# Third attention of a four-layer transformer kernel: query features in full blocks of 128

## The chip, the cores and the metric

One core of a Trainium2 chip runs the whole program. The metric is the device time of one execution in microseconds (us), the median of several runs. The engines are TensorE (PE, matmuls; PEld is its weight load), VectorE (DVE), ScalarE (ACT), GpSimd (POOL) and SyncE (SP, which starts DMAs). They run side by side and meet at semaphores.

## The reference

Four layers, each an attention over a context and a feed-forward part, with a layer norm ahead and the residual added behind. 16 sequences of 128 rows, model width 256. The change is in the third attention only:

```python
q_hk  = (x @ Wq.T)                     # 16 heads of 128
q_big = einsum('bshk,hkq->bshq', q_hk, w_kc_q)      # 192 features a head
q_big = q_big * cos_q + rotate_half(q_big) * sin_q  # turned by the row's position
kv_r  = rope(kv_c)
q_r = einsum('bshq,hqr->bhsr', q_big, W_qr)         # 64
k_r = einsum('bld,hdr->bhlr', kv_r, W_kr)
attn = softmax(einsum('bhsr,bhlr->bhsl', q_r, k_r))
ctx_c = einsum('bhsl,bld->bhsd', attn, kv_r)        # 64 a head
out = (ctx_c through w_kc_kv).reshape(...) @ Wo.T
```

`rotate_half` puts the second 96 of the 192 features, with a minus, in the place of the first 96, and the first in the place of the second.

## The kernel before

A sequence is a tile: 16 tiles, all fp32. Activations stay on the chip. The third attention is `latent_attn(2)`, with `rotary_tiles` for its tiles.

The setup (lines 1014 to 1073) folds weights once. PE multiplies W_qr and W_kr of each head into `dm` (L1028: 2 halves of 96 features x 16 heads), then w_kc_kv and Wo into `bf` (L1034), then Wq and w_kc_q into `af` (L1056), in 16 rounds of two heads. ACT copies each result from PSUM to SBUF (L1062, L1064, L1073). An fp32 matmul is two instructions on PE; a transpose is one.

The tiles: in iteration p, the first half of tile p's work is woven with the second half of tile p-1's. The 16 heads of tile p go through eight groups of two:

- `queries(p, g)` (PE, L1351): features of two heads as 2 halves x 96 rows x 128 columns into bank 4 or 5. Four matmuls per half, of 96 output features each.
- `turn(n)` (DVE, L1268, L1269): two products with the cosine and sine tables. It waits for the group's queries, and for POOL to be done with the buffer's last use.
- `rotate(n)` (POOL, L1245): adds the products of opposite halves.
- `rotated(p, g)` (PE, L1361): multiplies the turned features by `dm`, head 0 of the group to output rows 0-63 and head 1 to rows 64-127 of bank 6 or 7. It runs two groups behind the queries.
- `keys` (ACT, L1310): copies bank 6 after group 3 and bank 7 after group 7 to `rT`, then PE computes the scores (L1086) at the iteration's end.

Tile p-1's second half: DVE's row maxima `largest_dve` (L518), ACT's exponentials `exps_act` (L559), DVE's reciprocals `inverse_dve` (L523), POOL's shares `shares_pool` (L553), PE's transposes `turn` (L1369), ACT's copies (L1302), PE's `values` (L1092), ACT's `contexts` (L1306), PE's `project` (L1097), DVE's addition to X (L1291). Four blocks of four heads each. The layer norm of tile p+1 (`stats_dve`, `root_pool`, `normal_dve`, PE's `rows` L1338, ACT's `columns` L1298) is woven in too. Each engine follows an order written out by hand, and PE's queries wait for DVE's turning of two groups before.

Of the kernel before, what the change touches and what calls it, by code (L numbers as in the profile page):

```python
# [13 lines left out]
P = 128  # L14
# [3 lines left out]
H = 16  # L18
# [17 lines left out]
def const_layout():  # L36

    at, off = {}, 0
    for name, n in (("ident", P), ("ones", P), ("group", P), ("below", P), ("causal", P), ("pair", 2),
                    ("cosk", DC), ("sink", DC), ("cosq", 2 * P), ("sinq", 2 * P), ("digits", 4 * DIGITS), ("first", E2)):  # L40
        at[name] = (off, n)
        off += n
    return at, off
# [11 lines left out]
def place_values():  # L55

    at, n = place_layout()
    c = np.zeros((P, n), np.float32)
    r = np.arange(P)
    for name, v in (("under", r[:, None] < r[None, :]), ("later", np.arange(TILES * E2)[None, :] % TILES > 0), ("full", P * np.arange(TILES)[None, :]),  # L60
                    ("block", P * np.arange(48)[None, :]), ("index", np.arange(48)[None, :]), ("tile", np.arange(2 * TILES)[None, :] % TILES), ("slot", r[None, :]), ("part", r[:, None])):
        o, w = at[name]
        c[:, o:o + w] = v
    return c


def const_values():
# [27 lines left out]
    s, k = table(2 * HQ)  # L95
    put("cosq", np.concatenate([k.T[:HQ], k.T[HQ:]], 1), HQ)

    put("sinq", np.concatenate([s.T[HQ:], -s.T[:HQ]], 1), HQ)

# [53 lines left out]
def build(nc, ins, out, xrows, yrows):  # L153
    ctx = ExitStack()
    with ctx:
# [829 lines left out]
        def latent_attn(layer):  # L985
# [3 lines left out]
            S = sems(f"a{layer}", PIPE + " wr wv wkq wq f fs r rTs ql qp qs q rl rh")  # L989
            rot = layer == 2  # L990
            A = Arena()
            bf = A.take(8 * D)
            af = A.take(KC * H * 2 * HQ if rot else KC * H * DC)
# [3 lines left out]
            if rot:  # L997
                kq = A.take(H * 2 * HQ).rearrange("p (h q) -> p h q", h=H)
            else:
                kq = A.take(2 * H * P, HQ).rearrange("p (c h k) -> p c h k", c=2, h=H)  # L1000
# [8 lines left out]
            with nc.Block() as block:  # L1009
                @block.sync  # L1010
                def _(sp):

                    n = str(layer)
                    sp.dma_start(qr[0], ins[f"w{n}qr"][:, 0:8 * 2 * HQ]).then_inc(S["wr"], 16)
                    sp.dma_start(qr[1], ins[f"w{n}qr"][:, 8 * 2 * HQ:]).then_inc(S["wr"], 16)
                    sp.dma_start(kr, ins[f"w{n}kr"]).then_inc(S["wr"], 16)
                    sp.dma_start(kv, ins[f"w{n}kv"]).then_inc(S["wv"], 16)
                    sp.dma_start(wo, ins[f"w{n}o"]).then_inc(S["wv"], 16)
                    sp.dma_start(kq, ins[f"w{n}kq"]).then_inc(S["wkq"], 16)
                    sp.dma_start(wq, ins[f"w{n}q"]).then_inc(S["wq"], 16)  # L1020

                @block.tensor
                def _(pe):
# [13 lines left out]
                    if not rot:  # L1037
                        pe.wait_ge(S["fs"], 2)
                        for h in range(H):
                            for c in range(2):  # L1040
                                t = pe.matmul(ps[:, h // 8, (h % 8) * DC:(h % 8 + 1) * DC], kq[:, c, h, :], dm[:, c, h, :], start=(c == 0), stop=(c == 1))
                        t.then_inc(S["f"], 1)
                        pe.wait_ge(S["fs"], 3)
                        pe.wait_ge(S["wq"], 16)
                        for c in range(KC):
                            for h in range(H):
                                t = pe.matmul(ps[:, 4 + 2 * c + h // 8, (h % 8) * DC:(h % 8 + 1) * DC], wq[:, h, c * P:(c + 1) * P], mh[:, h, :], start=True, stop=True)
                        t.then_inc(S["f"], 1)
                    else:
                        pe.wait_ge(S["wq"], 16)  # L1050
                        for q in range(KC * H // 2):
                            c, h2 = q // (H // 2), 2 * (q % (H // 2))

                            pe.wait_ge(S["fs"], 1 if q < 4 else 2 if q < 8 else q - 5)
                            for k in range(2):
                                t = pe.matmul(ps[:, q % 8, k * 2 * HQ:(k + 1) * 2 * HQ], wq[:, h2 + k, c * P:(c + 1) * P], kq[:, h2 + k, :], start=True, stop=True)  # L1056
                            t.then_inc(S["f"], 1)

                @block.scalar
                def _(act):  # L1060
# [4 lines left out]
                    if not rot:  # L1065
                        act.wait_ge(S["f"], 3)
                        act.activation(mh, ps[:, 0:2, :].rearrange("p b (h d) -> p (b h) d", d=DC), ACT.Copy).then_inc(S["fs"], 1)
                        act.wait_ge(S["f"], 4)
                        act.activation(af.rearrange("p (b n) -> p b n", b=4), ps[:, 4:8, :], ACT.Copy).then_inc(S["fs"], 1)
                    else:  # L1070
                        for q in range(KC * H // 2):
                            act.wait_ge(S["f"], 3 + q)
                            act.activation(af[:, q * 4 * HQ:(q + 1) * 4 * HQ], ps[:, q % 8, 0:4 * HQ], ACT.Copy).then_inc(S["fs"], 1)  # L1073

            A.at = keep
            if rot:
                rotary_tiles(S, A, af, bf, dm)
            else:
                latent_tiles(S, af, bf)
# [152 lines left out]
        def rotary_tiles(S, A, af, bf, dm):  # L1232
            qc, qs, qr = (A.take(2 * 4 * P, HQ).rearrange("p (z f k s) -> p z f k s", z=2, f=2, k=2) for _ in range(3))
            XN = [xnT[:, :, :], A.take(KC * P).rearrange("p (c s) -> p c s", c=KC)]
            G8 = H // 2
            with nc.Block() as block:
                @block.gpsimd
                def _(pool):
# [9 lines left out]
                    for p in range(TILES + 1):  # L1248
                        for g in range(G8):
                            if p < TILES:  # L1250
                                rotate(G8 * p + g)
                            if p and g < 4:
                                shares_pool(pool, S, 4 * (p - 1) + g)
                            if g == 4 and p + 1 < TILES:
# [3 lines left out]
                def _(dve):  # L1258
                    def tab(name):
                        return const(name, HQ).rearrange("p (f a s) -> p f a s", f=2, a=1).to_broadcast([HQ, 2, 2, P])  # L1260

                    def turn(n):
                        u = n % 2
                        q = ps[0:HQ, 4 + u, :].rearrange("p (f k s) -> p f k s", f=2, k=2)
# [3 lines left out]
                        dve.tensor_tensor(qc[:, u, :, :, :], q, tab("cosq"), ALU.mult)  # L1268
                        dve.tensor_tensor(qs[:, u, :, :, :], q, tab("sinq"), ALU.mult).then_inc(S["qp"], 1)  # L1269
# [3 lines left out]
                    for p in range(TILES + 1):  # L1273
                        if p:
                            largest_dve(dve, S, 4 * p - 4)
                            largest_dve(dve, S, 4 * p - 3)
                        for g in range(G8):
                            if p < TILES:
                                turn(G8 * p + g)
                            if p and g < 4:  # L1280
                                inverse_dve(dve, S, 4 * p - 4 + g)
                            if p and g == 0:
                                largest_dve(dve, S, 4 * p - 2)
                                largest_dve(dve, S, 4 * p - 1)
                            if g == 4 and p + 1 < TILES:
                                stats_dve(dve, S, p + 1, 1.0)
                            if g == 5 and p + 1 < TILES:
# [7 lines left out]
                def _(act):  # L1295
                    def columns(k):
                        act.wait_ge(S["xT"], k + 1)
                        act.activation(XN[k % 2], ps[:, 6, 0:D].rearrange("p (c s) -> p c s", c=KC), ACT.Copy).then_inc(S["xnT"], 1)  # L1298
# [9 lines left out]
                    def keys(k, a):  # L1308
                        act.wait_ge(S["r"], G8 * k + 4 * a + 4)
                        act.activation(rT[:, 4 * a:4 * a + 4, :], four(6 + a), ACT.Copy).then_inc(S["rTs"], 1)  # L1310

                    columns(0)
                    for p in range(TILES + 1):
# [7 lines left out]
                        if p < TILES:  # L1321
                            keys(p, 0)
                        if p:
# [4 lines left out]
                        if p < TILES:  # L1328
                            keys(p, 1)

                @block.tensor
                def _(pe):
                    def rows(k):
                        pe.wait_ge(S["xn"], k + 1)
                        if k:
                            pe.wait_ge(S["rTs"], 2 * k - 1)
                        for c in range(KC):
                            t = pe.transpose(ps[:, 6, c * P:(c + 1) * P], xn[:, c * P:(c + 1) * P], ident)  # L1338
                        t.then_inc(S["xT"], 1)

                    def queries(p, g):
                        n = G8 * p + g
# [4 lines left out]
                        for f in range(2):  # L1347
                            for k in range(2):
                                for c in range(KC):
                                    o = (c * H + 2 * g + k) * 2 * HQ + f * HQ  # L1350
                                    t = pe.matmul(ps[0:HQ, 4 + g % 2, (2 * f + k) * P:(2 * f + k + 1) * P], af[:, o:o + HQ], XN[p % 2][:, c, :], start=(c == 0), stop=(c == KC - 1))  # L1351
                        t.then_inc(S["ql"], 1)

                    def rotated(p, g):
                        n = G8 * p + g
                        if p and g == 4:
                            pe.wait_ge(S["rTs"], 2 * p)
                        for f in range(2):
                            pe.wait_ge(S["qs"], 2 * n + f + 1)
                            for k in range(2):  # L1360
                                t = pe.matmul(ps[DC * k:DC * k + DC, 6 + g // 4, (g % 4) * P:(g % 4 + 1) * P], dm[:, f, 2 * g + k, :],  # L1361
# [1199 lines left out]
```

## Time and profile before

| | |
|---|---|
| median of 3 runs | 2309.06 us (2308.62 to 2309.45) |
| the profiled execution | 2312.87 us, its span 2310.9 us |
| PE busy | 1861.4 us, 81% |
| DVE busy | 1324.8 us, 57% |
| POOL busy | 769.0 us, 33% |
| ACT busy | 733.1 us, 32% |
| tiles of the third attention | from 1161 to 1640 us of the span |

The span runs from the first to the last instruction. Busy time of PE is from the starts of matmuls to their modelled ends; they are pipelined, so the distance from one start to the next says more than a duration. The clock column is the TensorE clock that was granted, as a share of 2.4 GHz.

### The profile page before, as it was taken

What the parts mean: (1) busy time and instruction counts of PE and PEld (TensorE: products, weight loads), DVE (VectorE), ACT (ScalarE), POOL (GpSimd) and SP (SyncE); (2) the same over time, 40 slices, a digit from 0 to 9 for tenths busy, and PEclk for the clock granted to TensorE, in tenths of its full rate; (3) what the DMA queues carried; (4) which work ended last, traced back from release to release, by engine and by line L of the source; (5) the groups of instructions that cost most, each with busy time, mean ns of one, the idle gap of its engine ahead of it and who ended that gap; (6) DMA issues with size and microseconds to landing.
All of it is one profiled execution on the core that took longest, in us unless ns stands there. A gap on an engine that the chain in (4) does not pass through costs nothing. (4 is left out here: it accounts for less than half of the span.)

```text
span 2310.9 us, 32470 instructions
## 1 busy us (share of the span) xinstructions
PE 1861.4 (81%) x11341; PEld 1245.0 (54%) x11341; DVE 1324.8 (57%) x2744; ACT 733.1 (32%) x2760; POOL 769.0 (33%) x774
## 2 busy tenths in 40 slices
PE   6988989876899933333599999999789979997595
PEld 4653333326777711111478888888545546665472
DVE  4767999991455556777244444444455225565534
ACT  4762212210455511111223333333211115563240
POOL 3653454540233320000045555555100003332345
PEclk7999999986899965555599999999699978997697
DMA  5000000004000010000300000000100000004253
GB/s 210 2 2 1 0 0 0 0 0 128 1 1 1 1 40 0 0 0 0 128 1 1 2 1 1 2 1 2 56 1 0 1 22 1 1 1 159 67 140 118
DMA packets 20736, 63.20 MB, mean 27 GB/s; under 512 B 4700, under 2 KB 13084, under 8 KB 18260
## 3 DMA queue, kind: packets, MB, share of 16 engines
q1 hardware_dynamic: 16228, 49.41, 6.0%
q0 software_dynamic: 4368, 11.93, 2.1%
q8 instruction: 87, 1.43, 0.3%
q14 instruction: 53, 0.43, 0.1%
HBM read 50.95 MB, written 10.35 MB: 27 GB/s over the span
## 5 line engine op out<-in xcount | busy, mean ns | idle before, releaser
L559 ACT ACTIVATE prb<-ps,nmx 128x128 f32<-128x128 f32 x1024 | 362.2, 377 | 102.6 <-DVE nmx L518 102.2
L553 POOL TENSOR_TENSOR prb<-prb,rden 128x512 f32<-128x512 f32 x256 | 266.4, 1041 | 355.0 <-DVE rden L523 355.0
L1245 POOL TENSOR_TENSOR arena<-arena 96x256 f32<-96x256 f32 x256 | 181.0, 726 | 211.5 <-DVE arena L1269 210.8
L559 ACT ACTIVATION_READ_ACCUMULATOR prb<-ps,nmx 128x1 f32 x1024 | 221.7, 216 | 0.0
L527 DVE COPY prT<-ps 128x512 f32<-128x512 f32 x192 | 130.7, 681 | 128.1 <-PE ps L573 126.7
L518 DVE TENSOR_REDUCE nmx<-ps 128x4 f32<-128x512 f32 x256 | 171.1, 680 | 35.1 <-PE ps L1086 33.9
L1268 DVE TENSOR_TENSOR arena<-ps,C 96x512 f32<-96x512 f32 x128 | 87.3, 682 | 162.6 <-PE ps L1351 162.6
L846 PE MATMUL ps<-arena 128*128 128x512 f32 x256 | 132.5, 641 | 26.0 <-DVE X L964 22.1
L573 PE MATMUL ps<-C,prb 128*128 128x128 f32 x768 | 124.8, 287 | 22.9 <-POOL prb L553 12.2
L846 PE MATMUL ps<-arena,xnT 128*128 128x512 f32 x256 | 131.6, 638 | 14.5 <-DVE X L964 10.7
L1919 PE MATMUL ps<-arena 128*128 128x512 f32 x256 | 121.7, 620 | 4.7 <-DVE arena L2056 4.2
L1351 PE MATMUL ps<-xnT,arena 128*96 128x128 f32 x1024 | 122.8, 276 | 0.5 <-ACT xnT L1298 0.5
L1351 PE MATMUL ps<-arena 128*96 128x128 f32 x1024 | 120.9, 274 | 0.0
L1097 PE MATMUL ps<-arena,cT 128*128 128x256 f32 x512 | 120.8, 384 | 0.0
L1351 PEld LDWEIGHTS ps<-xnT,arena 128*96 128x96 f32 x1024 | 115.5, 165 | 7.9 <-DVE arena L1269 5.7
L1351 PEld LDWEIGHTS ps<-arena 128*96 128x96 f32 x1024 | 113.9, 163 | 8.3 <-DVE arena L1269 7.3
L573 PEld LDWEIGHTS ps<-C,prb 128*128 128x128 f32 x768 | 88.0, 145 | 54.1 <-POOL prb L553 34.0
L237 POOL TENSOR_TENSOR rstd<-vr,mhalf 128x1 f32<-128x1 f32 x32 | 30.4, 949 | 257.9 <-DVE vr L229 247.9
L1097 PEld LDWEIGHTS ps<-arena,cT 128*128 128x128 f32 x512 | 94.1, 191 | 16.0 <-issue 5.0
L821 POOL TENSOR_TENSOR arena<-arena 128x2048 f32<-128x2048 f32 x16 | 73.6, 4602 | 73.3 <-DVE arena L974 73.3
L1601 PE MATMUL ps<-arena 128*128 128x128 bf16 x32 | 6.3, 301 | 100.7 <-DVE arena L1450 100.7
L1269 DVE TENSOR_TENSOR arena<-ps,C 96x512 f32<-96x512 f32 x128 | 86.7, 677 | 0.0
(332 smaller groups left out, 3526.2 us busy)
## 6 DMA issues: line engine op xcount, KB each, us to landing
y_rows<-prb SPq DMA_DIRECT2D x47, 128.0 KB, 1.7
arena<-in_ctx_pairs SPq DMA_DIRECT2D x4, 1024.0 KB, 7.9
arena<-in_w3gu SPq DMA_DIRECT2D x1, 4096.0 KB, 14.5
X<-in_x SPq DMA_DIRECT2D x1, 2048.0 KB, 9.8
arena<-in_w0r SPq DMA_DIRECT2D x1, 2048.0 KB, 14.6
arena<-in_w0e SPq DMA_DIRECT2D x1, 2048.0 KB, 18.9
arena<-in_w1o SPq DMA_DIRECT2D x1, 2048.0 KB, 12.6
arena<-in_w1q SPq DMA_DIRECT2D x1, 2048.0 KB, 23.2
```

Of the source, the lines that this page charges most:

```text
L518: dve.tensor_reduce(nmx[:, heads(b)], four(b), AX.X, ALU.max, negate=True).then_inc(S["mx"], 1)
L527: dve.tensor_copy(prT[:, heads(g % 4), :], four(4)).then_inc(S["prTs"], 1)
L553: pool.tensor_tensor(PR[k % 2][:, heads(b), :], PR[k % 2][:, heads(b), :], cols(rden[:, heads(b)], P), ALU.mult).then_inc(S["nrm"], 1)
L559: t = act.activation(PR[k % 2][:, h, :], ps[:, b, (h % 4) * P:(h % 4 + 1) * P], ACT.Exp, bias=nmx[:, h:h + 1], accum_out=sums[:, h:h + 1])
L573: t = pe.transpose(ps[:, 4, h * P:(h + 1) * P], PR[k % 2][:, 4 * b + h, :], ident)
L846: pe.matmul(ps[:, bank + q, :], xTs[u][:, c, :], w[:, (c * 4 + q) * 512:(c * 4 + q + 1) * 512], start=(c == 0), stop=False)
L1097: t = pe.matmul(ps[:, bank, 0:D], cT[:, c * P:(c + 1) * P], w[:, c * D:(c + 1) * D], start=(c == 0), stop=(c == 7))
L1245: pool.tensor_tensor(qr[:, u, f, :, :], qc[:, u, f, :, :], qs[:, u, 1 - f, :, :], ALU.add).then_inc(S["qs"], 1)
L1268: dve.tensor_tensor(qc[:, u, :, :, :], q, tab("cosq"), ALU.mult)
L1269: dve.tensor_tensor(qs[:, u, :, :, :], q, tab("sinq"), ALU.mult).then_inc(S["qp"], 1)
L1351: t = pe.matmul(ps[0:HQ, 4 + g % 2, (2 * f + k) * P:(2 * f + k + 1) * P], af[:, o:o + HQ], XN[p % 2][:, c, :], start=(c == 0), stop=(c == ...
L1919: t = pe.matmul(ps[:, z + j, :], wt[:, c * 1024 + f:c * 1024 + f + P], x[c], start=(c == 0), stop=(c == KC - 1))
```

## The change

The heads' 192 features are cut otherwise. In a half of 96 features, the first 64 and the last 32 are separated. Four heads (`i`) make three blocks of 128 rows: block 0 holds the first 64 features of heads 0 and 1, block 1 those of heads 2 and 3, block 2 the last 32 of all four. Two blocks make a group; the groups go (0, 1), (2, 2 of the next four heads), (0, 1 of the next four), so six groups a tile instead of eight, and a group has blocks of one kind. The table of turns follows the new cut and is loaded in the setup.

`rotated` multiplies the parts of a block: two of 64 rows by 64 columns for blocks 0 and 1, each 2 halves, on diagonal quarters of the array (block 1 on the other diagonal), and four of 32 rows by 64 columns for block 2. Blocks 0 and 1 write banks 6 and 7; block 2's four parts write the four halves of both banks and are added there.

The setup's fold of W_qr and W_kr makes 64 matmuls of 64 rows, alternately 64 and 32 columns of weights, instead of 32 of 96 columns. ACT copies each `af` round in two instructions.

Orders: the next tile's first queries run ahead of the scores; DVE takes four maxima and the first reciprocal behind the first turning, the other three reciprocals behind the second; POOL takes the first shares behind the first addition and the other three behind the second; both copies of the keys wait for all six groups; the rows of the next tile are transposed in bank 3.

```diff
+            def seat(h):
+                i, j = divmod(h, 4)
+                return i, j // 2, j % 2 if j < 2 else 3 - j
...
+                    for f in range(2):
+                        for h in range(H):
+                            i, pp, v = seat(h)
+                            q = wqr[h // 8][:, h % 8, f * HQ:(f + 1) * HQ]
+                            m, r = 2 * i + pp, 64 * pp + 32 * v
+                            pe.matmul(ps[DC * v:DC * v + DC, f, m * DC:(m + 1) * DC], q[:, 0:64], kr[:, h, :], start=True, stop=True)
+                            t = pe.matmul(ps[r:r + 32, 2, (4 * f + i) * DC:(4 * f + i + 1) * DC], q[:, 64:HQ], kr[:, h, :], start=True, stop=True)
...
+                        act.activation(afv[:, c, :, i, pp, :].rearrange("p f (v j) -> p v f j", v=2), both[:, :, :, 0:64], ACT.Copy).then_inc(S["fs"], 1)
+                        act.activation(afv[:, c, :, i, 2, 64 * pp:64 * pp + 64].rearrange("p f (v j) -> p v f j", v=2), both[:, :, :, 64:HQ], ACT.Copy).then_inc(S["fs"], 1)
...
+            G6 = NB // 2
+            def blocks(g):
+                i = 2 * (g // 3)
+                return (((i, 0), (i, 1)), ((i, 2), (i + 1, 2)), ((i + 1, 0), (i + 1, 1)))[g % 3]
...
+                            if p and g == 0:
+                                shares_pool(pool, S, 4 * p - 4)
+                            if p and g == 1:
+                                for b in range(1, 4):
+                                    shares_pool(pool, S, 4 * p - 4 + b)
...
+                            if p and g == 0:
+                                for b in range(4):
+                                    largest_dve(dve, S, 4 * p - 4 + b)
+                                inverse_dve(dve, S, 4 * p - 4)
+                            if p and g == 1:
+                                for b in range(1, 4):
+                                    inverse_dve(dve, S, 4 * p - 4 + b)
...
-                                    t = pe.matmul(ps[0:HQ, 4 + g % 2, (2 * f + k) * P:(2 * f + k + 1) * P], af[:, o:o + HQ], XN[p % 2][:, c, :], start=(c == 0), stop=(c == KC - 1))
+                                    t = pe.matmul(ps[:, 4 + g % 2, (2 * f + k) * P:(2 * f + k + 1) * P], af[:, o:o + P], XN[p % 2][:, c, :], start=(c == 0), stop=(c == KC - 1))
...
-                        for f in range(2):
-                            pe.wait_ge(S["qs"], 2 * n + f + 1)
-                            for k in range(2):
-                                t = pe.matmul(ps[DC * k:DC * k + DC, 6 + g // 4, (g % 4) * P:(g % 4 + 1) * P], dm[:, f, 2 * g + k, :],
-                                              qr[:, g % 2, f, k, :], start=(f == 0), stop=(f == 1))
+                        pe.wait_ge(S["qs"], 2 * n + 2)
+                        for k in range(2):
+                            i, b = blocks(g)[k]
+                            early = (b == 2) == (i % 2 == 1)
+                            s = slice(i * P, (i + 1) * P)
+                            for f in range(2):
+                                x = qr[:, g % 2, f, k, :]
+                                if b < 2:
+                                    for v in range(2):
+                                        r = DC * (v if b == 0 else 1 - v)
+                                        t = pe.matmul(ps[r:r + DC, 6 + b, s], da[DC * v:DC * v + DC, f, 2 * i + b, :], x[DC * v:DC * v + DC, :], start=(early and f == 0), stop=(not early and f == 1))
+                                else:
+                                    for v in range(4):
+                                        r = DC * (v % 2 if v < 2 else 3 - v)
+                                        t = pe.matmul(ps[r:r + DC, 6 + v // 2, s], db[32 * v:32 * v + 32, f, i, :], x[32 * v:32 * v + 32, :], start=(early and f == 0), stop=(not early and f == 1))
...
+                                if g == 2:
+                                    turn(4 * p - 4)
+                                if g == 3:
+                                    turn(4 * p - 3)
+                                    turn(4 * p - 2)
                                 if g == 4:
                                     values(p - 1, 0)
+                                    turn(4 * p - 1)
+                                if g == 5:
                                     values(p - 1, 1)
                                     project(p - 1, 0)
...
+                        if p < TILES:
+                            rotated(p, G6 - 2)
+                            rotated(p, G6 - 1)
                         if p:
                             project(p - 1, 1)
+                        if p + 1 < TILES:
+                            queries(p + 1, 0)
                         if p < TILES:
                             scores(p, 0)
                             scores(p, 1)
```

## Rows read from the trace of the kernel before

**Rows 1.** Page, part 2: TensorE and its clock in 40 slices of the span.

```profile
PE   6988989876899933333599999999789979997595
PEclk7999999986899965555599999999699978997697
```

**Rows 2.** Busy time by stretch: from:to, length, then each engine, granted clock, DMA share, GB/s.

```profile
1131.60:1142.00 10.40, 10.40 (x64) 10.30 (x64) 0.00 (x0) 0.00 (x0) 0.00 (x0) 0.50 1.01 433
...
1147.00:1158.00 11.00, 10.66 (x66) 10.36 (x64) 0.00 (x0) 9.12 (x17) 0.00 (x0) 1.00 0.00 0
...
1212.70:1619.60 406.90, 406.90 (x3724) 343.82 (x3726) 199.18 (x402) 149.91 (x573) 219.22 (x293) 1.00 0.01 1
```

**Rows 3.** Timeline of TensorE over one tile: start, length (us), line, shape (rows*columns of weights).

```profile
1273.76 5.48 PE L1351 MATMUL ps<-xnT,arena 128*96 128x128 f32 x48
1279.17 0.66 PE L1361 MATMUL ps<-arena 96*64 96x128 f32 x8
1279.76 0.66 PE L1369 MATMUL ps<-C,prb 128*128 128x128 f32 x4
1280.25 1.91 PE L1351 MATMUL ps<-xnT,arena 128*96 128x128 f32 x16
1282.09 0.66 PE L1361 MATMUL ps<-arena 96*64 96x128 f32 x8
...
1292.03 0.66 PE L1361 MATMUL ps<-arena 96*64 96x128 f32 x8
1292.52 1.03 PE L1092 MATMUL ps<-prT,KVA 128*64 128x512 f32 x4
...
1299.83 1.09 PE L1361 MATMUL ps<-arena 96*64 96x128 f32 x16
1300.86 2.06 PE L1086 MATMUL ps<-KVT,rT 64*128 64x128 f32 x32
1302.84 0.68 PE L1351 MATMUL ps<-arena 128*96 128x128 f32 x4
```

**Rows 4.** Groups by line, 1300 to 1500 us: busy us, mean ns; idle before, releaser.

```profile
L1245 POOL TENSOR_TENSOR arena<-arena 96x256 f32<-96x256 f32 x110 | 77.8, 726 | 91.5 <-DVE arena L1269 91.2
L1351 PE MATMUL ps<-arena 128*96 128x128 f32 x512 | 60.4, 274 | 0.0
...
L559 ACT ACTIVATE prb<-ps,nmx 128x128 f32<-128x128 f32 x112 | 39.4, 377 | 16.6 <-DVE nmx L518 16.6
L1268 DVE TENSOR_TENSOR arena<-ps,C 96x512 f32<-96x512 f32 x56 | 38.2, 682 | 70.4 <-PE ps L1351 70.4
...
L553 POOL TENSOR_TENSOR prb<-prb,rden 128x512 f32<-128x512 f32 x28 | 29.0, 1037 | 0.0
...
L1302 ACT ACTIVATE prT<-ps 128x512 f32<-128x512 f32 x28 | 17.0, 606 | 31.8 <-PE ps L1369 31.8
```

**Rows 5.** Timeline of TensorE in the second attention, whose query weights are 128 columns wide.

```profile
644.59 1.95 PE L1177 MATMUL ps<-xnT,arena 128*128 128x128 f32 x16
646.37 0.60 PE L573 MATMUL ps<-C,prb 128*128 128x128 f32 x4
```

**Rows 6.** Timeline of the third attention's setup, TensorE and ScalarE.

```profile
1131.59 2.82 PE L1028 MATMUL ps<-kfold,prb 64*96 64x64 f32 x16 [11.71 <-DMA kfold<-in_w2kr]
...
1142.02 5.05 PE L1034 MATMUL ps<-arena 128*64 128x256 f32 x32
...
1146.99 10.67 PE L1056 MATMUL ps<-arena 128*128 128x192 f32 x64
...
1151.19 0.49 ACT L1073 ACTIVATE arena<-ps 128x384 f32<-128x384 f32 x1 [0.16 <-PE ps L1056]
```

**Rows 7.** Timeline of TensorE in the fourth attention, where the granted clock is 0.50.

```profile
1904.15 2.08 PE L2196 MATMUL ps<-xnT,arena 128*128 128x128 f32 x8
1906.15 2.07 PE L2185 MATMUL ps<-arena 64*128 64x128 f32 x8
1908.15 0.47 PE L573 MATMUL ps<-C,prb 128*128 128x128 f32 x1
```

More of the change, by code:

```diff
@@ L1036, in _ @@
                     pe.wait_ge(S["wkq"], 16)
-                    if not rot:
-                        pe.wait_ge(S["fs"], 2)
-                        for h in range(H):
[L1040 to L1054, printed above, removed]
-                            for k in range(2):
-                                t = pe.matmul(ps[:, q % 8, k * 2 * HQ:(k + 1) * 2 * HQ], wq[:, h2 + k, c * P:(c + 1) * P], kq[:, h2 + k, :], start=True, stop=True)
-                            t.then_inc(S["f"], 1)
+                    pe.wait_ge(S["fs"], 2)
+                    for h in range(H):
+                        for c in range(2):
+                            t = pe.matmul(ps[:, h // 8, (h % 8) * DC:(h % 8 + 1) * DC], kq[:, c, h, :], dm[:, c, h, :], start=(c == 0), stop=(c == 1))
+                    t.then_inc(S["f"], 1)
+                    pe.wait_ge(S["fs"], 3)
+                    pe.wait_ge(S["wq"], 16)
+                    for c in range(KC):
+                        for h in range(H):
+                            t = pe.matmul(ps[:, 4 + 2 * c + h // 8, (h % 8) * DC:(h % 8 + 1) * DC], wq[:, h, c * P:(c + 1) * P], mh[:, h, :], start=True, stop=True)
+                    t.then_inc(S["f"], 1)
                 @block.scalar
@@ L1064, in _ @@
                     act.activation(bf.rearrange("p (b n) -> p b n", b=4), ps[:, 4:8, :], ACT.Copy).then_inc(S["fs"], 1)
[L1065 to L1073, printed above, removed]
+                    act.wait_ge(S["f"], 3)
+                    act.activation(mh, ps[:, 0:2, :].rearrange("p b (h d) -> p (b h) d", d=DC), ACT.Copy).then_inc(S["fs"], 1)
+                    act.wait_ge(S["f"], 4)
+                    act.activation(af.rearrange("p (b n) -> p b n", b=4), ps[:, 4:8, :], ACT.Copy).then_inc(S["fs"], 1)
             A.at = keep
[L1076 to L1079, printed above, removed]
+            latent_tiles(S, af, bf)
         def latent_scores_pe(pe, k, a):
@@ L1248, in _ @@
                     for p in range(TILES + 1):
-                        for g in range(G8):
+                        for g in range(G6):
                             if p < TILES:
[L1251 to L1254, printed above, removed]
+                                rotate(G6 * p + g)
+                            if p and g == 0:
[3 more added lines that the diff above has]
+                                    shares_pool(pool, S, 4 * p - 4 + b)
+                            if g == 3 and p + 1 < TILES:
                                 root_pool(pool, S, p + 1)
@@ L1328, in _ @@
                         if p < TILES:
+                            keys(p, 0)
                             keys(p, 1)
@@ L1390, in scores @@
                                 pe.wait_ge(S["xo"], k)
+                        if a:
+                            pe.wait_ge(S["xnT"], min(k + 2, TILES))
                         latent_scores_pe(pe, k, a).then_inc(S["sc"], 1)
                     rows(0)
+                    queries(0, 0)
                     for p in range(TILES + 1):
-                        for g in range(G8):
+                        for g in range(1, G6):
                             if p < TILES:
```

177 lines of the change are left out of this document (113 added, 64 removed).

## The prediction, made before the changed kernel ran

> **What bounds the kernel now.** I began with the busy shares and the 40 slices [rows 1]: TensorE (PE) is the busiest engine, and slices 21 to 28, in which the third attention lies, show it at 9 in PE and 9 in PEclk. Next the busy time by stretch [rows 2]. From 1212.7 to 1619.6 us, fourteen tiles, PE is busy for 406.90 of 406.90 us at a granted clock of 1.00, while VectorE (DVE) has 199 and GpSimd (POOL) 219 us. So a tile costs 406.9 / 14 = 29.06 us, and it is PE's program order that sets it. Only PE instructions count there; what DVE, ScalarE (ACT) and POOL gain is worth nothing while their results come in time. Then I read one tile of PE in order of time [rows 3], from start to start, since the durations overlap. Last the setup ahead of the tiles [rows 6], which the change also rewrites: PE is busy all through it, at clock 0.50 (1.2 GHz) until 1142 us and at 1.00 (2.4 GHz) from 1147 [rows 2].
>
> **One tile before** [rows 3]. An fp32 matmul is two instructions on PE. The query groups (line 1351, eight of 16 instructions) take 5.41 (1273.76 to 1279.17, three of them), four times 1.84 (1280.25 to 1282.09) and once 1.91: 14.68 us. The turned features (L1361, eight groups of 8) take 0.59 (1279.17 to 1279.76) or a little less each and 1.03 for the last two together: 4.46 us. The rest (turned shares, values, rows, projection, scores) is 29.08 - 14.68 - 4.46 = 9.94 us and stays, 1302.84 - 1273.76 being the whole.
> Two rates matter; one instruction lasts 0.27 [rows 4]. Full-width instructions start (1.91 - 0.27) / 15 = 0.109 us apart. The L1361 instructions go alternately to column halves 0-63 and 64-127, and 16 of them start (1.09 - 0.27) / 15 = 0.055 us apart: two tiles of the array work at once. L1086, alternating row halves, has (2.06 - 0.27) / 31 = 0.058. A group of 8 at 0.055 would be 0.44 and takes 0.59, so going from the full array to a part and back costs 0.15 us a group at the high clock.
>
> **Part 1, queries.** Instead of 64 matmuls of 96 output features, 48 of 128: 96 instructions instead of 128. Weights of 128 columns are in a row of the second attention: (1.95 - 0.27) / 15 = 0.112 apart, and 16 take 1.78 to the next start [rows 5]. Five groups are followed by a switch of array shape (1.84 + 0.04 = 1.88), one by another query group (1.79): 11.2 us. Gain 3.5 us a tile.
>
> **Part 2, turned features.** Instead of 64 instructions there are 128. Four groups hold full blocks (64 rows by 64 columns, two diagonal quarters at a time, 16 instructions): like the 16 of L1361, 1.03 each, 4.12. Two groups hold the blocks of rests (32 rows by 64 columns, four row strips in turn, 32 instructions). The trace has no case of more than two parts at work. Bounds: two at a time, 32 x 0.056 + 0.15 = 1.95 us; four at a time, 8 rounds x 0.112 + 0.15 = 1.05 us. The four strips go to four different halves of banks 6 and 7, so nothing in the output keeps them apart, and the two row halves of L1086 already load their 128-column weights beside each other (a single stream of those cannot go below 0.109). I take 1.05. One more switch, between the last two groups, of different shape: 0.1. Sum 4.12 + 2.10 + 0.10 = 6.3, against 4.46: +1.85 (+3.65 at the other bound). If the second block of a full group, which uses the two quarters that the first leaves idle, runs beside it, a group is 4 x 0.112 + 0.15 = 0.6 and the sum 4.6: +0.15. If the two row halves shut each other out (both write bank 6 + b; in L1086 they write different banks, so the trace has no such case), a group is 16 x 0.109 + 0.15 = 1.9: +0.88 x 4 a tile more.
> On strips the Trainium skill ("TensorE: Matmul & The Clock Gate", Part 3) reports a gain of 3.07 for four row strips. By it the rests would be 32 x 0.109 / 3.07 + 0.15 = 1.3 us a group, an estimate from that page, nearer my value than the other bound; no run here shows it yet.
> Net a tile: -3.5 + 1.85 = -1.65, over 16 tiles -26 us.
>
> **Part 3, order and waits.** DVE's turnings fall from 16 to 12 instructions of 0.68 us, POOL's additions from 16 to 12 of 0.73 [rows 4], all of unchanged length in each partition: off the path, no gain. What must stay in time: the four maxima now run before the first reciprocal, and three reciprocals before DVE's third turning. I followed it from the end of a tile's first queries, with the durations of [rows 4] (a maximum taken as long as one turning instruction, 0.68, both over 512 columns; a head's exponential 39.4 / 112 = 0.35, a share 1.04, turning and addition twice 0.68 and 0.73): scores end at 2.0, exponentials at about 3.6, 5.0, 6.4, 7.8, reciprocals at 4.2, 5.9, 6.5, 7.9, DVE's third turning ends at 9.3. PE asks for it ahead of its fifth query group, at about 11.0. The first shares leave POOL at 5.4, PE wants them at 6.7; the second to fourth at 8.2, 9.2, 10.3, wanted at 10.0, 10.5, 14.9; POOL's third addition ends at 11.7, wanted at 12.9. The smallest margin is 1.1 us. Queries ahead of the scores cover ACT's two copies of the turned keys (0.6 each), which now both wait for the last group: keys at about 1.4 us after it, behind 1.85 us of projection and 1.8 of queries. I cost all this at nothing; without cover, each microsecond would cost 16.
>
> **Part 4, setup.** PE's first part (L1028) is 64 instructions of 96-column weights in 1142.02 - 1131.59 = 10.4 us, 0.16 apart, at the low clock [rows 2, 6]. It becomes 64 matmuls, 128 instructions, alternately 64 and 32 columns wide. Its pace is that of the weights (0.16 for 96 columns), so 0.107 for 64; without any switch 128 x 0.107 = 13.7 us: +3.4. But each change of shape may cost. At the low clock 128 moving columns take twice 0.107, so eight instructions 1.71; they take 2.00 us to the next start on either side of a change between full array and row half [rows 7]: 0.29 a change. The weights here are narrower and load faster, so I take 0.2: 64 x (0.213 + 0.2) = 26.5, +16; bounds +3 and 64 x 0.50 - 10.4 = +22. In no row do a 64 and a 32 columns wide part follow each other; L1361 to L1092 (96 and 128 rows, both 64 columns) shows only 0.05 of cost [rows 3].
> The Trainium skill ("TensorEngine Tiling", Key Properties) says that changing the tiling mode, not just the tile, drains TensorE, and lists 64 and 32 columns as different modes. The change of rows 7 agrees (0.29); without the rule I would stand between the bounds rather than near the upper one.
> ACT copies each round in two instructions, 256 and 128 elements, where one of 384 stood. 512 elements take 0.61 [rows 4], 384 take 0.49 [rows 6], so 0.12 less per 128: 0.37 + 0.25 = 0.62, and a PE round lasts 10.4 / 16 = 0.65. 0 to +1 over the 16 rounds, I take 1. Should the clock rise later than before, behind this thinner work, the folding of the output weights (L1034, 5.0 us) would take up to twice as long where it now partly runs at 2.4 GHz: up to +2, in the bound. The table of turns (512 KB more, last in SP's queue) lands beside this work; the constants are 256 KB shorter, 0.6 us at the 433 GB/s of [rows 2], not counted. Setup +17.
>
> **Sum.** -26 + 17 = -9, on the profiled execution 2312.9 (span 2310.9): about 2304. The runs' median is 2309.06, 3.8 below that execution, so 2300.
>
> **Rivals.**
> *Rests only in pairs, setup as above.* Two groups of 1.95: +0.15 a tile, +2; with +17: +19, so 2328, slower. For it: every row with parts shows exactly two. Against it: nothing ties the strips in pairs. It turns from gain to loss where a round of four takes more than about 0.18 us.
> *Changes of width are free.* Strips in fours and +4 in the setup: -22, 2287.
> *All four quarters at work.* -3.5 + 0.15 a tile is -54; with the setup -37, 2272 (2259 where widths are free). For it: the quarters are disjoint; against it: PE would have to start work that stands eight instructions further on in its queue.
> *Pairs, free widths.* +2 +4: 2315.
> *Row halves that share a bank wait, or the new order is late.* +56 -9, or 1 to 2 us of waits a tile that eat the gain: 2325 to 2356.
> *The new order brings something of its own.* It cannot: PE has no wait in these tiles to remove.
>
> **Chances.** Forecast 0.34; free widths 0.20; pairs 0.17; quarters 0.13; pairs with free widths 0.08; bank or order 0.08. What a measurement of this kernel can tell from no change is about 0.2%, 4.6 us. Faster: 0.29 of the forecast, 0.20 and 0.13, 0.62; within: 0.05 of the forecast and 0.03, 0.08; slower 0.30. The range runs from the quarters to the pairs, 2270 to 2331; of the likeliest case alone 2293 to 2306.
>
> **What would show it.** The spacing of the rests' matmuls within a group (0.028 against 0.056), of the full ones (0.055, 0.028 or 0.109), the tile period (27.4; 29.2; 25.7), PE's busy share of the tiles (below 1.00 means the order is late), and the length of the setup's first part (26 against 14 us). A prediction that misses will most likely do so by one of the two rates that no row shows: strips in fours, and the change of width.

## The result and the profile after

| | before | after |
|---|---|---|
| median of 4 runs | 2309.26 us | 2268.14 us (2265.69 to 2270.28) |
| ratio | | 0.9821 (95% interval 0.9804 to 0.9838) |
| span of the profiled execution | 2310.9 us | 2265.8 us |
| PE, DVE, POOL busy | 1861, 1325, 769 us | 1815, 1286, 725 us |

The change makes the kernel 41 us faster. The forecast was 2300 us, 9 less than before, in a range from 2270 to 2331. The numbers worked out below are for the profiled executions, whose spans differ by 45.1 us; the one of the kernel before was 3.6 us above its median.

The busy time by stretch answers to [rows 2]: the setup's first part, its last part (L1282), and fourteen tiles (1216.4 to 1575.8; the row stops at 1570.0 so as to hold tiles only).

```profile
1127.88:1151.78 23.90, 23.90 (x129) 14.67 (x129) 0.00 (x0) 0.00 (x0) 0.00 (x0) 0.50 0.63 268
1156.99:1168.00 11.01, 10.67 (x66) 10.37 (x64) 0.00 (x0) 9.91 (x33) 0.00 (x0) 1.00 0.00 0
1216.40:1570.00 353.60, 353.60 (x4106) 298.66 (x4105) 165.20 (x346) 145.13 (x570) 179.43 (x235) 1.00 0.01 2
```

TensorE is as full as before, and its order still sets the time: 353.60 of 353.60 us at a granted clock of 1.00. What changed is the length of a tile. VectorE's addition to X, once a tile, gives the period: (1575.81 - 1216.41) / 14 = 25.67 us, against 29.07.

```profile
1216.41 0.42 DVE L1368 TENSOR_TENSOR X<-ps,X 128x256 f32<-128x256 f32 x1 [6.04 <-PE ps L1082]
...
1575.81 0.42 DVE L1368 TENSOR_TENSOR X<-ps,X 128x256 f32<-128x256 f32 x1 [5.82 <-PE ps L1082]
```

One tile in TensorE's timeline, as [rows 3] show it for before (L1429 are the queries, L1446 the full blocks, L1450 the rests, L1457 the transposes of the shares, L1071 the scores):

```profile
1318.96 1.95 PE L1429 MATMUL ps<-xnT,arena 128*128 128x128 f32 x16
1320.84 2.06 PE L1071 MATMUL ps<-KVT,rT 64*128 64x128 f32 x32
1322.82 3.84 PE L1429 MATMUL ps<-xnT,arena 128*128 128x128 f32 x32
1326.59 0.68 PE L1446 MATMUL ps<-arena 64*64 64x128 f32 x16
1327.20 0.66 PE L1457 MATMUL ps<-C,prb 128*128 128x128 f32 x4
1327.70 1.95 PE L1429 MATMUL ps<-xnT,arena 128*128 128x128 f32 x16
1329.58 1.10 PE L1450 MATMUL ps<-arena 32*64 32x128 f32 x32
1330.61 1.09 PE L1457 MATMUL ps<-C,prb 128*128 128x128 f32 x8
...
1344.65 1.95 PE L1429 MATMUL ps<-arena 128*128 128x128 f32 x16
```

A rests group takes 1.03 us from its start to the next (1329.58 to 1330.61), with (1.10 - 0.27) / 31 = 0.027 between starts on average: four parts of the array at work. A full group takes 0.61 (1326.59 to 1327.20), (0.68 - 0.27) / 15 = 0.027: four as well. In [rows 3] the turned features had only two. A query group takes 1.88.

That four parts are at work shows directly at the head of the full group. This is the same timeline, of only what had started by 1326.70:

```profile
1326.59 0.35 PE L1446 MATMUL ps<-arena 64*64 64x128 f32 x4
```

Four instructions have started, all within 0.35 - 0.32 = 0.03 us (the first ones of a group last 0.32). In the program the first four of the 16 use only two quarters, each for two instructions, and in [rows 3] one part takes an instruction only every 2 x 0.055 us. So these four are the first ones of the four quarters, and two of them were started ahead of others that stand before them in the program.

The setup's first part, in the timeline:

```profile
1127.88 0.47 PE L1266 MATMUL ps<-kfold,prb 64*64 64x64 f32 x2 [11.31 <-DMA kfold<-in_w2kr]
1128.29 0.42 PE L1267 MATMUL ps<-kfold,prb 64*32 64x64 f32 x2
1128.63 0.47 PE L1266 MATMUL ps<-kfold,prb 64*64 64x64 f32 x2
...
1151.43 0.42 PE L1267 MATMUL ps<-kfold,prT 64*32 64x64 f32 x2
1151.78 5.28 PE L1272 MATMUL ps<-arena 128*64 128x256 f32 x32
1156.99 10.67 PE L1282 MATMUL ps<-arena 128*128 128x192 f32 x64
...
1171.43 7.25 PE L1429 MATMUL ps<-xnT,arena 128*128 128x128 f32 x48 [0.47 <-ACT xnT L1375]
```

It takes 23.9 us instead of 10.4: a matmul of two instructions has 0.40 (64 columns) or 0.35 us (32) to the next start, and they go one after the other.

Where the 45.1 us went: the tiles, from the first queries to the last addition, 477.9 to 423.3 us, -54.7; the setup, from its first DMA to the first queries, 37.9 to 51.2 us, +13.4; the stages ahead, which are unchanged but for shorter constants, -3.3; the stages behind, -0.5. In the traces of the changed kernel and of its variants below, which have the same stages ahead, the first DMA of the setup starts anywhere from 1118.6 to 1121.5 us; the one trace of the kernel before has it at 1123.5. So most of the 3.3 can be the spread between executions. The medians, 41 us apart, are what the tiles and the setup alone come to.

### The profile page after: what moved, and what is told of

It is laid out like the page before. It is cut to its first block and busy times, and to the rows that moved or that the text cites. A ratio compares the mean times of both kernels' runs of the same rounds, so it can differ in the third digit from the quotient of the medians.

```text
span 2265.8 us, 33426 instructions
## 1 busy us (share of the span) xinstructions
PE 1814.7 (80%) x11900; PEld 1200.3 (53%) x11917; DVE 1285.5 (57%) x2680; ACT 730.3 (32%) x2777; POOL 724.5 (32%) x710
## 5 line engine op out<-in xcount | busy, mean ns | idle before, releaser
L561 POOL TENSOR_TENSOR prb<-prb,rden 128x512 f32<-128x512 f32 x256 | 265.2, 1041 | 369.6 <-DVE rden L531 369.6
L567 ACT ACTIVATION_READ_ACCUMULATOR prb<-ps,nmx 128x1 f32 x1024 | 228.0, 223 | 0.0
L1323 POOL TENSOR_TENSOR arena<-arena 128x256 f32<-128x256 f32 x192 | 135.3, 729 | 183.7 <-DVE arena L1347 183.7
L1346 DVE TENSOR_TENSOR arena<-ps,arena 128x512 f32<-128x512 f32 x96 | 66.0, 688 | 96.5 <-PE ps L1429 81.2
L1082 PEld LDWEIGHTS ps<-arena,cT 128*128 128x128 f32 x512 | 93.0, 191 | 27.4 <-issue 17.2
L1429 PE MATMUL ps<-xnT,arena 128*128 128x128 f32 x768 | 94.9, 279 | 0.5 <-ACT xnT L1375 0.5
L1429 PE MATMUL ps<-arena 128*128 128x128 f32 x768 | 93.2, 276 | 0.0
L1429 PEld LDWEIGHTS ps<-xnT,arena 128*128 128x128 f32 x768 | 91.0, 195 | 2.4 <-ACT xnT L1375 0.7
L538 DVE BATCH_NORM_STATS2 ST<-X 128x6 f32<-128x256 f32 x64 | 26.7, 418 | 114.5 <-PEq L1013 55.9
L1429 PEld LDWEIGHTS ps<-arena 128*128 128x128 f32 x768 | 89.4, 192 | 1.5 <-issue 0.2
## 6 DMA issues: line engine op xcount, KB each, us to landing
arena<-in_w1o SPq DMA_DIRECT2D x1, 2048.0 KB, 13.4
```

Source lines behind the costliest of these rows:

```text
L561: pool.tensor_tensor(PR[k % 2][:, heads(b), :], PR[k % 2][:, heads(b), :], cols(rden[:, heads(b)], P), ALU.mult).then_inc(S["nrm"], 1)
L567: t = act.activation(PR[k % 2][:, h, :], ps[:, b, (h % 4) * P:(h % 4 + 1) * P], ACT.Exp, bias=nmx[:, h:h + 1], accum_out=sums[:, h:h + 1])
L1082: t = pe.matmul(ps[:, bank, 0:D], cT[:, c * P:(c + 1) * P], w[:, c * D:(c + 1) * D], start=(c == 0), stop=(c == 7))
L1323: pool.tensor_tensor(qr[:, u, f, :, :], qc[:, u, f, :, :], qs[:, u, 1 - f, :, :], ALU.add).then_inc(S["qs"], 1)
L1346: dve.tensor_tensor(qc[:, u, :, :, :], q, tab(0, g), ALU.mult)
L1429: t = pe.matmul(ps[:, 4 + g % 2, (2 * f + k) * P:(2 * f + k + 1) * P], af[:, o:o + P], XN[p % 2][:, c, :], start=(c == 0), stop=(c == KC - 1))
```

## The experiments

Each is the changed kernel with one edit; the changed kernel's ratio, 0.9821, is what they stand against. Differences in us are differences of these ratios, times 2309; the interval of each ratio is 3 to 7 us to either side.

**Which parts work beside each other: the diagonals.** Both blocks of a full group are put on the same diagonal.

```diff
-                return i, j // 2, j % 2 if j < 2 else 3 - j
+                return i, j // 2, j % 2
...
-                                        r = DC * (v if b == 0 else 1 - v)
+                                        r = DC * v
...
-                                        r = DC * (v % 2 if v < 2 else 3 - v)
+                                        r = DC * (v % 2)
```

> The two blocks of a full group use the same two quarters of the array (first head of each pair to output rows 0-63 in both) instead of the two opposite diagonals; the heads' seats follow, so the result is the same. Theory A (a block runs beside the one before it because its quarters are free): a full group's 16 matmul instructions go from 0.027 to 0.055 us apart, its start-to-next from 0.61 to about 1.03, four groups a tile, so the tile period goes from 25.7 to 27.4 us and the time from 2268 to about 2295. The groups of rests stay at 1.03. Theory B (parts of 64 rows by 64 columns simply start twice as often as parts of 96 by 64, whatever quarter they use): no change, 2268.

Measured: 2291.61 us, ratio 0.9921 (0.9905 to 0.9938), 23 us more than the changed kernel. TensorE's timeline:

```profile
1334.79 1.09 PE L1446 MATMUL ps<-arena 64*64 64x128 f32 x16
1335.81 0.66 PE L1457 MATMUL ps<-C,prb 128*128 128x128 f32 x4
...
1338.18 1.10 PE L1450 MATMUL ps<-arena 32*64 32x128 f32 x32
1339.21 1.09 PE L1457 MATMUL ps<-C,prb 128*128 128x128 f32 x8
```

The full group goes from 0.61 to 1.02 us; the rests stay at 1.03. Same instructions, same shapes, same banks: only which quarter the second block uses differs. So the second block ran beside the first because its quarters were free. Four groups, 16 tiles, 0.41 us: 26 us, close to the 23. That is nearly all of the 29 us between the prediction's forecast for the tiles (-26) and the result (-54.7): with both blocks on one diagonal the tile period is 27.31 us, where 27.4 was forecast.

**The setup: order of the widths.** All matmuls of 64 columns (L1270 below) first, then all of 32 (L1268).

```diff
-                    for f in range(2):
-                        for h in range(H):
+                    for narrow in range(2):
+                        for f in range(2):
+                            for h in range(H):
...
+                                if narrow:
+                                    t = pe.matmul(ps[r:r + 32, 2, (4 * f + i) * DC:(4 * f + i + 1) * DC], q[:, 64:HQ], kr[:, h, :], start=True, stop=True)
+                                else:
+                                    pe.matmul(ps[DC * v:DC * v + DC, f, m * DC:(m + 1) * DC], q[:, 0:64], kr[:, h, :], start=True, stop=True)
```

> In the setup all 32 matmuls of 64 columns come first and then all 32 of 32 columns, instead of alternating; nothing else. Theory A (the setup's first part is long because of its 63 changes of shape): it goes from 23.9 us to at most 128 x 0.107 = 13.7, and to 5 to 7 if different column parts run beside each other; time 2250 to 2258. Theory B (it is long because twice as many instructions each cost about 0.19 us at the low clock, whatever their order): 23.9 us again, 2268.

Measured: 2252.66 us, ratio 0.9756 (0.9739 to 0.9772), 15 us less than the changed kernel and 56 less than before: the best version here. TensorE's timeline:

```profile
1126.54 1.12 PE L1270 MATMUL ps<-kfold,prb 64*64 64x64 f32 x16 [11.30 <-DMA kfold<-in_w2kr]
...
1130.15 0.65 PE L1268 MATMUL ps<-kfold,prb 64*32 64x64 f32 x16
1130.57 0.65 PE L1268 MATMUL ps<-kfold,prT 64*32 64x64 f32 x16
...
1132.44 5.84 PE L1275 MATMUL ps<-arena 128*64 128x256 f32 x32 [0.36 <-DMA arena<-in_w2o]
1142.45 12.32 PE L1285 MATMUL ps<-arena 128*128 128x192 f32 x64 [4.17 <-issue]
```

The first part falls from 23.9 to 5.9 us, little more than half of what it took before the change although it has twice the instructions: 16 of 32 columns take 0.42 us, four parts at work, where two of them took 0.35. The setup as a whole, from its first DMA to the first queries, takes 39.9 us instead of 51.2, so 11.3 of these 18.0 us are gained; the rest of the span's 15.2 lies in stages that the edit doesn't touch. TensorE now stands idle for 4.17 us ahead of L1285. I read this as the wait for `wq`, whose 2 MB went out last but one, at 1122.25, and landed 20.1 us later, at 1142.4; the trace itself writes "issue", and no run here moved that load. The last part takes 12.32 us instead of 10.67, at a granted clock of 0.86 instead of 1.00.

**Same-kind blocks in one group.** Four of six groups get one full block and one of rests.

```diff
-                return (((i, 0), (i, 1)), ((i, 2), (i + 1, 2)), ((i + 1, 0), (i + 1, 1)))[g % 3]
+                return (((i, 0), (i, 1)), ((i + 1, 0), (i, 2)), ((i + 1, 1), (i + 1, 2)))[g % 3]
...
-                        for k in range(2):
+                        for k in ((1, 0) if g % 3 == 1 else (0, 1)):
                             i, b = blocks(g)[k]
-                            early = (b == 2) == (i % 2 == 1)
+                            early = b < 2
```

> Four of six groups a tile hold one block of full parts and one of rests, two groups hold two full blocks: same matmuls, another grouping. Theory A (opposite diagonals and free changes of shape matter): in a mixed group the full block is alone with 8 instructions 0.055 apart, 0.44, the rests 16 instructions 0.027 apart, 0.45, plus 0.1 for the change of shape and 0.15 for going back: 1.14 a group; a tile's turned features go from 4.5 to 4 x 1.14 + 2 x 0.61 = 5.8 us, 16 x 1.3 = 20 more, 2289. Theory B (the grouping is free): 2268.

Measured: 2282.1 us, ratio 0.9873 (0.9857 to 0.989), 12 us more. TensorE's timeline (L1447 the full blocks, L1451 the rests), first a mixed group, then the last two of a tile:

```profile
1335.84 0.67 PE L1451 MATMUL ps<-arena 32*64 32x128 f32 x16
1336.44 0.65 PE L1447 MATMUL ps<-arena 64*64 64x128 f32 x8
1337.02 1.09 PE L1458 MATMUL ps<-C,prb 128*128 128x128 f32 x8
...
1348.16 0.67 PE L1451 MATMUL ps<-arena 32*64 32x128 f32 x16
1348.75 0.68 PE L1447 MATMUL ps<-arena 64*64 64x128 f32 x16
1349.36 0.67 PE L1451 MATMUL ps<-arena 32*64 32x128 f32 x16
```

A mixed group takes 0.60 + 0.58 = 1.18 us, as expected. Eight instructions of a full block alone need as long as sixteen of two blocks on opposite diagonals. What the expectation missed is at the tile's end, where the full blocks of the last two groups meet, pair up and take one 0.61. So the grouping is not free.

**First reciprocal and shares ahead of the second turning.** They go back behind it.

```diff
                             if p and g == 0:
                                 for b in range(4):
                                     largest_dve(dve, S, 4 * p - 4 + b)
-                                inverse_dve(dve, S, 4 * p - 4)
                             if p and g == 1:
-                                for b in range(1, 4):
+                                for b in range(4):
                                     inverse_dve(dve, S, 4 * p - 4 + b)
...
-                            if p and g == 0:
-                                shares_pool(pool, S, 4 * p - 4)
                             if p and g == 1:
-                                for b in range(1, 4):
+                                for b in range(4):
                                     shares_pool(pool, S, 4 * p - 4 + b)
```

> The first reciprocal and the first shares go behind the second turning and the second addition, together with the other three. Theory A (the order is worth what it hides): VectorE's second turning ends 5.7 us after the tile's first queries, GpSimd's second addition 7.2, the first shares 8.2, and TensorE asks for them at 6.3: it waits 1.9 us a tile, 16 x 1.9 = 30, about 2298. Theory B, as the prediction had it (order brings nothing of its own, everything is in time): 2268.

Measured: 2290.97 us, ratio 0.9904 (0.9887 to 0.9921), 19 us more.

TensorE's timeline (L1443 the full blocks, L1454 the transposes, L561 the shares):

```profile
1335.75 0.68 PE L1443 MATMUL ps<-arena 64*64 64x128 f32 x16
1337.96 0.66 PE L1454 MATMUL ps<-C,prb 128*128 128x128 f32 x4 [1.53 <-POOL prb L561]
```

TensorE now waits 1.53 us a tile for GpSimd's first shares; with the full group's end that is 2.21 us to the next start instead of 0.61, and 1.6 x 16 = 26, as the spans of the profiled executions have it (25.1). The expected wait was 1.9. The kernel before had no such wait, so this order earns nothing against it; but with six groups a tile it is needed: leaving it out costs about half of the change's gain.

**Queries ahead of the scores.** They go back behind them.

```diff
                     rows(0)
-                    queries(0, 0)
                     for p in range(TILES + 1):
-                        for g in range(1, G6):
+                        for g in range(G6):
...
-                        if p + 1 < TILES:
-                            queries(p + 1, 0)
                         if p < TILES:
                             scores(p, 0)
```

> The next tile's first queries go back behind the scores; nothing else, so VectorE still turns them ahead of the four maxima. Theory A (they are worth the start they give VectorE): the queries end 3.9 us after the scores begin, the turning at 5.3, the maxima from there instead of from 1.4, the first shares at about 9.2 where TensorE asks at 8.2, the second and third another 0.2 late: 1.0 to 1.5 us of wait a tile for GpSimd's shares, 16 to 24 more, 2284 to 2292. Theory B (TensorE has the same work in either order and everything is in time): 2268.

Measured: 2281.69 us, ratio 0.9874 (0.9845 to 0.9903), 12 us more.

```profile
1333.34 0.68 PE L1446 MATMUL ps<-arena 64*64 64x128 f32 x16
1334.81 0.66 PE L1457 MATMUL ps<-C,prb 128*128 128x128 f32 x4 [0.79 <-POOL prb L561]
```

The same wait again, for the same shares, 0.79 us: VectorE's maxima start later. The group takes 1.47 us to the next start instead of 0.61, 0.86 x 16 = 14 us. Only the first share is late, by a little less than the 1.0 expected; the expectation had something for the second and third as well.

**How far on TensorE finds free parts.** The rests are ordered strip by strip, over both blocks: eight instructions of one strip in line, the fourth strip 24 behind the first; full blocks quarter by quarter, four in line.

```diff
...
+                            for v in range(4):
+                                for k in range(2):
...
+                                    for f in range(2):
+                                        t = pe.matmul(ps[r:r + DC, 6 + v // 2, s], db[32 * v:32 * v + 32, f, i, :], qr[32 * v:32 * v + 32, g % 2, f, k, :], start=(early and f == 0), stop=(not early and f == 1))
```

> The same matmuls of the turned features, but ordered part by part: all eight instructions of one row strip (both blocks, both halves) before those of the next; in a full group the four of one quarter before those of the next. Nothing else. In the changed kernel the fourth strip's first instruction stands 6 behind the first strip's, the fourth quarter's 10 behind. Here they stand 24 and 12 behind. Theory A (TensorE starts any instruction of its queue whose part is free, this far on at least): groups of rests stay at 1.03 us to the next start, full groups at 0.61, time 2268. Theory B (it looks only about ten instructions on): strips run one or two at a time, a rests group takes 2 to 3.5 us and a full one 0.8 to 1.1; a tile 3 to 6 us more, time 2315 to 2365.

Measured: 2311.48 us, ratio 1.0012 (1.0 to 1.0023), 44 us more: the whole gain is gone. TensorE's timeline (L1453 the full blocks, L1444 the rests, L1460 the transposes):

```profile
1341.84 0.69 PE L1453 MATMUL ps<-arena 64*64 64x128 f32 x16
1342.46 0.65 PE L1460 MATMUL ps<-C,prb 128*128 128x128 f32 x4
...
1344.83 2.56 PE L1444 MATMUL ps<-arena 32*64 32x128 f32 x32
1347.32 0.87 PE L1460 MATMUL ps<-C,prb 128*128 128x128 f32 x6
```

The rests take 2.49 us instead of 1.03, the full group still 0.62. Each theory held for one kind of group. 2 x 16 x 1.46 is 47 us, near the 44. The head of the rests group, what had started by 1345.32 and by 1345.33, shows how it runs:

```profile
1344.83 0.76 PE L1444 MATMUL ps<-arena 32*64 32x128 f32 x5
1344.83 0.81 PE L1444 MATMUL ps<-arena 32*64 32x128 f32 x6
```

The fifth instruction starts 0.76 - 0.27 = 0.49 us behind the first, so up to there the group goes at the pace of one part. The sixth starts with it, at 0.81 - 0.32 = 0.49 (0.32 is how long the first one of a part lasts), and from there on mostly two parts are at work. The trace doesn't name the part, but the pace fits only one order: the first five are of the first strip, and the sixth is the first of the second strip. It stands only eight instructions behind the group's first, nearer than the 12 that the full group bridges, and yet it waits. Is it the strips, or the eight in line?

**Four in line.** The rests strip by strip inside each block, the loop over blocks outside again.

```diff
                         for k in range(2):
...
+                            for v in range(4 if b == 2 else 0):
+                                r = DC * (v % 2 if v < 2 else 3 - v)
+                                for f in range(2):
+                                    t = pe.matmul(ps[r:r + DC, 6 + v // 2, s], db[32 * v:32 * v + 32, f, i, :], qr[32 * v:32 * v + 32, g % 2, f, k, :], start=(early and f == 0), stop=(not early and f == 1))
```

> As the run with eight instructions in line for each row strip (2.49 us a rests group, 2311 us in all), but with four: inside each block the four instructions of one strip stand together, so the fourth strip stands 12 behind the first, as the fourth quarter of a full group did there without loss (0.61). Theory A (what counts is how many instructions of one part stand in line, or how far behind the next free part stands, not what kind of part it is): rests groups take 1.03 us again, 2268 in all. Theory B (row strips bear no line at all, quarters do): they stay above 1.5 us, 2285 to 2311.

Measured: 2268.28 us, ratio 0.9826 (0.9809 to 0.9842), the changed kernel's time.

```profile
1330.61 1.17 PE L1444 MATMUL ps<-arena 32*64 32x128 f32 x32
1331.71 1.09 PE L1457 MATMUL ps<-C,prb 128*128 128x128 f32 x8
```

And the head of the rests group (L1444), what had started by 1330.70:

```profile
1330.61 0.36 PE L1444 MATMUL ps<-arena 32*64 32x128 f32 x4
```

The group takes 1.10 us, 0.07 more than in the changed kernel. Strips bear four in line nearly as well as in turn. All four strips start within 0.04 us, the fourth of them 12 instructions behind the first with nine unstarted ones ahead of it. With eight in line the second strip, eight behind, waited 0.49 us, until the fifth of the first strip had started and three of it were left. So it isn't the distance to the next free part that sets the limit, at least up to 12, but how many instructions of one part stand in line: one at work and three waiting held nothing up, and more did. Whether a distance beyond 12 matters, no run shows.

## Why the prediction was wrong, and where it was right

The step that failed is in part 2: "Four groups hold full blocks (64 rows by 64 columns, two diagonal quarters at a time, 16 instructions): like the 16 of L1361, 1.03 each". They take 0.61, so the four groups cost 2.4 us a tile and not 4.12. The prediction priced the group by the nearest row, in which only two parts exist. That the second block's quarters are free was seen, but given only 0.13, for one reason, that TensorE "would have to start work that stands eight instructions further on in its queue". No row spoke for or against that, and the same reasoning should have spoken against the rests, which were given four at a time although their fourth strip stands six on. The run on one diagonal shows the size: 0.41 us a group, 64 groups, 26 us. With 0.6 a group the prediction's own rival gave 2272 with the setup as forecast, 4 us from the result. The range was drawn to that rival's rounded time, 2270, and ended 2 us too high.

Point by point:
- Bound by TensorE's order, other engines free of charge: right. PE stays busy all through the tiles.
- Queries: 11.2 us a tile forecast; five groups of 1.88 and one of 1.89 are 11.3. Right but for the group followed by another query group, which was to take 1.79.
- Rests: 1.05 forecast, 1.03 measured. The rival with strips in pairs (1.95) falls. With four strips at work the starts lie 0.027 us apart on average, against 0.055 with two parts and 0.109 for the full array, so the pace is four times the full array's. The Trainium skill's 3.07 ("TensorE: Matmul & The Clock Gate", Part 3), by which I had written 1.3 us, is lower than what this trace shows.
- Row halves that share a bank: the rival of 1.9 a group falls, as both halves of a full block write one bank and the group takes 0.61.
- Switch between the last two groups: from the rests to the next full group it takes 1.04 us, as to the full array, so the extra 0.1 wasn't there.
- Order: in time, right. "It cannot" bring anything holds against the kernel before, but without it the six groups would wait, as two runs show (19 and 12 us).
- Setup: forecast 26.5 us for the first part, measured 23.9; +17 in all, measured +13.4. That the changes of width are dear is right, since sorting them takes 18 us away. The size is near by luck: the 13.7 us without any switch was no floor, as the sorted parts run beside each other in 5.9, and against that a change costs (23.9 - 5.9) / 64 = 0.28 us and not 0.2. The two errors nearly cancel. The rival with free widths took the same 13.7 and was about 8 us too high in this part. With the Trainium skill's rule in "TensorEngine Tiling (Array Packing)", Key Properties, that another tiling mode drains TensorE, this trace agrees for 64 against 32 columns, by these 0.28 us. ACT's two copies a round cost nothing: L1282 has 10.67 us, as L1056 had [rows 6].
- The stages ahead: 3.3 us in the two traces, of which the prediction had counted none, and which the change doesn't explain.

The sum with measured terms: queries -3.39, turned features +0.05, the rest of a tile -0.05, together -3.4 a tile. 16 tiles are -54, the setup +13: -41, as the medians have it; with the -3 ahead, -44, against -45.1 for the spans.

## What to carry to other kernels

Small matmuls should be laid out so that neighbours in the queue use different parts of the array, opposite diagonals included, and grouped so that all of one shape stand together; price such a group by parts that can be busy, not by the nearest row that had fewer. Keep short what one part has in line: four instructions were fine, eight cost all that the change had brought. And when a stage loses a quarter of its steps, look again at what the steps used to cover.

## What the runs showed of the hardware that I had not expected

- TensorE does work of different parts out of program order. A part's two instructions of an fp32 matmul follow each other in the program, and yet the first instructions of all four quarters, the last of them ten behind the first, start within 0.03 us, and the group goes on at 0.027 us a start, a quarter of the full array's 0.109.
- What stops this is the line of one part, not the distance. With four instructions of a row strip in line, 32 take 1.10 us, and the fourth strip starts at once although it stands 12 behind. With eight in line they take 2.49, and the second strip, eight behind, starts only 0.49 us later, when three of the first are left.
- Alternating 64 and 32 columns at the low clock costs 0.37 us a matmul on average (23.9 / 64). Sorted, the same 64 matmuls take 5.9 us, 0.09 each.
